# Folding the second layer's query weights into its key, position and bias tables, in a two-layer cross-attention kernel

## The chip, the cores and the metric

The kernel runs on the eight cores of one Trainium2 chip. Each core takes 8 of the 64 batches and shares nothing with the others. The metric is the device time of the slowest core, in microseconds (us).

## The reference, cut to what matters

Layer 0 is a cross-attention with 16 query heads, 4 key heads, rotary positions and a gated MLP; the change leaves its arithmetic alone. Layer 1 takes its output x1 (128 rows of 128 per batch) and the context (77 rows of 128):

```python
q = einsum('bqh,hnd->bqnd', x1, Wq)
k = einsum('bch,hnd->bcnd', context, Wk)
v = einsum('bch,hnd->bcnd', context, Wv)
r = einsum('brh,hnd->brnd', position_encoding, Wr)
ac = einsum('bqnd,bcnd->bnqc', q + content_bias, k)
bd = _rel_shift(einsum('bqnd,brnd->bnqr', q + position_bias, r), 77)
ef = einsum('bqnd,snd->bnqs', q + segment_bias, segment_encoding)
ef = where(segment_matrix, ef[..., 1:], ef[..., :1])
probs = softmax((ac + bd + ef) / sqrt(64) - 1e30 * content_mask)
attn = einsum('bnqc,bcnd->bqnd', probs, v)
out = layernorm(attn @ Wo + x1), then relu MLP, then layernorm
```

Every product of q is a product of x1 Wq with a table, so it may be written as x1 times (Wq table), where the table is k, r or a segment vector.

## The kernel before

Every engine's program is written out by hand, step by step, in `step0(t)` and `step1(s)`; an engine goes through its program strictly in order and semaphores order it against the others. `step0(t)` runs for t = -3 to 8. In step t TensorE transposes batch t's probabilities (L433) and weighs values, transposes the rotated queries of batch t+1 (L412), forms its scores in two halves (L422), runs MLP parts of batches t-1 and t-2 (L457, L465, L476) and projects batch t+2 (L85 to L87, products of three F32R matmuls of high and low parts). VectorE adds the mask to each half (L1062), ScalarE takes the exponentials of each half (L821), VectorE sums and divides (L1071, L1075). Layer 1 lags by `LAG = 9` steps and runs batch by batch in `step1(s)`.

What layer 1 needs is slipped into those steps:

- `relative_positions` and `position_biases` (L369) form the tables R (all heads by 204 positions) and position_bias R in steps -1 to 2, and `segment_weights` (L379) the segment columns in step -1.
- `project_keys` (L355) forms the keys of two batches at a time in steps 0, 1, 11 and 13; ScalarE evicts them (L849) into KT1, one head to each half of the partitions and zeros in the other.
- `project_q1` (L496) forms the queries of batch t-3 in step t, eight fp32 matmuls of 128 columns into two PSUM banks; VectorE evicts both (`evict_q1`, L1173) into QT1, batches innermost (stride 4).
- `positions` (L513) forms x1's products with R in 16 pieces, 32 queries of each of 4 batches at a time, fp32 with 216 columns; 8 of them at step 6 (the first group of 4 batches), the others around step 10. VectorE and ScalarE evict them (L1180, L888); SP stores them to DRAM and loads them skewed, which is the relative shift; GpSimd adds the mask table (L1444), and VectorE adds the segment term (L1186).
- `scores1` (L545) multiplies QT1 with KT1, two fp32 halves of four matmuls a batch, and VectorE adds T (L1197).

All the slipped-in pieces share PSUM banks 3, 4 and 5. `layer_out(t)` waits until layer 0's MLP has left them, and `pieces_out()` until every piece issued so far has been evicted:

```python
def pieces_out():
    reach("rb_out", g["rb_out"], issued["r"])
    reach("key_out", g["key_out"], issued["key"])
    reach("q_out", e["q_out"], issued["q"])
    ...
```

## Time and profile before

| | |
|---|---|
| median of 3 runs | 349.7 us (348.62 to 349.81) |
| profiled execution, its own time | 349.07 us |
| its span, slowest core (core 4) | 347.2 us |
| spans of the eight cores | 344.3 to 347.2 us |
| TensorE / VectorE / ScalarE / GpSimd busy | 85% / 70% / 61% / 38% |
| mean granted TensorE clock, by core | 0.946 to 0.957 |

The span is what the profiler sees between the first and the last instruction; the execution's own time is 1.9 us longer. A granted clock of 1.00 is 2.4 GHz, one of 0.5 is 1.2 GHz. Busy shares are means over a start (loads and weight preparation, to about 38 us), eight like steps of layer 0, a passage with the position products, eight like steps of layer 1, and a tail. Each "x" counts instructions; an fp32 matmul issues two.

### The profile page before, as it was taken

How to read it: one execution, taken by the hardware profiler on the slowest of the kernel's cores; microseconds unless marked ns; L12 is line 12 of the kernel's file. 1: busy time of each engine (PE TensorE's matmuls, PEld its weight loads, DVE VectorE, ACT ScalarE, POOL GpSimd, SP SyncE). 2: the span in 40 equal slices, each digit the busy share in tenths (PEclk: the TensorE clock that was granted, in tenths of full speed). 3: DMA queues.
4: the chain of work that ended last, by engine and by line, in shares of the span. 5: the costliest groups of instructions: out<-in, count | busy, mean ns of one | idle time of the engine just before them, and what ended most of it. 6: DMA issues, size and time to landing. Idle time of an engine off the chain costs nothing.

```text
span 347.2 us, 6056 instructions; the slowest of 8 cores (344.3 to 347.2 us)
## 1 busy us (share of the span) xinstructions
PE 295.6 (85%) x2048; PEld 256.9 (74%) x2048; DVE 242.0 (70%) x440; ACT 213.4 (61%) x594; POOL 131.0 (38%) x115
## 2 busy tenths in 40 slices
PE   0886988989898989859788997999998989898873
PEld 0675766858596969559685997888898879797863
DVE  3797397686888888876614878573765784868654
ACT  3488797887858585921624135654778577674841
POOL 0627044271818182830006306051242644445031
PEclk9987698999999999969899898999999999999998
DMA  7996010101026100000635300222450303000000
GB/s 160 279 309 153 0 32 2 32 0 32 3 84 166 46 1 9 0 8 28 268 133 185 100 3 0 102 102 116 192 202 2 107 3 110 0 9 9 3 8 25
DMA packets 14934, 26.23 MB, mean 76 GB/s; under 512 B 5507, under 2 KB 10680, under 8 KB 14776
## 3 DMA queue, kind: packets, MB, share of 16 engines
q1 hardware_dynamic: 14904, 25.84, 23.3%
q8 instruction: 17, 0.28, 0.3%
...
## 4 chain that ended last, share of the span: by engine, by line
PE 57%; DVE 18%; ACT 14%; issue 7%; DMA 1%; SPq 1%; POOL 1%; DVEq 0%; POOLq 0%; ACTq 0%
PE ps L545 9%; ACT P L821 8%; PE ps L513 6%; PE ps L422 5%; PE ps L465 5%; PE ps L568 4%; PE ps L496 4%; PE ps L433 4%; DVE RS L1071 3%; PE ps L355 3%; DVE P L1075 2%; PE ps L476 2%; PE ps L85 2%; DVE QB L1083 2%; DVE T L1095 2%
## 5 line engine op out<-in xcount | busy, mean ns | idle before, releaser
L821 ACT ACTIVATE P<-P,MX 128x77 f32<-128x77 f32 x256 | 67.5, 355 | 0.7 <-DVE MX L1201 0.7
L433 PE MATMUL ps<-ident,P 128*77 128x128 f32 x256 | 35.9, 286 | 15.4 <-DVE P L1075 15.2
L773 ACT COPY PT<-ps 77x512 f32<-77x512 f32 x64 | 34.0, 587 | 18.4 <-PE ps L433 18.4
L433 PEld LDWEIGHTS ps<-ident,P 128*77 128x77 f32 x256 | 29.3, 152 | 19.4 <-DVE P L1075 18.8
L1438 POOL TENSOR_TENSOR T<-segf,DS 128x1232 f32<-128x1232 f32 x8 | 18.1, 2266 | 60.8 <-DVE QT L1211 60.8
L1071 DVE TENSOR_REDUCE RS<-P 128x8 f32<-128x616 f32 x32 | 25.3, 791 | 20.1 <-ACT P L821 20.0
L1075 DVE TENSOR_TENSOR P<-P,RS 128x616 f32<-128x616 f32 x32 | 30.7, 958 | 1.1
L782 ACT COPY AT<-ps 128x512 f32<-128x512 f32 x32 | 18.7, 588 | 19.5 <-PE ps L568 13.2
L1197 DVE TENSOR_TENSOR P<-ps,T 128x616 f32<-128x616 f32 x16 | 12.7, 796 | 23.8 <-PE ps L545 23.8
L1448 POOL TENSOR_TENSOR rs<-ve,halfneg 128x1 f32<-128x1 f32 x16 | 13.9, 881 | 33.4 <-DVE ve L1237 33.4
L1379 POOL TENSOR_TENSOR T<-QE,rope_q 128x1024 f32<-128x1024 f32 x7 | 19.2, 2742 | 11.2 <-ACT QE L830 11.2
L1444 POOL TENSOR_TENSOR BD<-BD,WM 128x1232 f32<-128x1232 f32 x8 | 21.4, 2675 | 2.2 <-DMA BD<-bd_scratch 2.2
L1414 POOL TENSOR_TENSOR rs<-ms,halfneg 128x1 f32<-128x1 f32 x8 | 4.8, 602 | 46.1 <-DVE ms L1118 46.1
L888 ACT COPY ev<-ps 128x432 f32<-128x432 f32 x16 | 8.2, 520 | 21.4 <-PE ps L513 21.4
L1062 DVE TENSOR_TENSOR P<-ps,MK 128x616 f32<-128x616 f32 x16 | 12.7, 796 | 12.1 <-PE ps L422 12.0
L422 PE MATMUL ps<-KT,QT 128*128 128x154 f32 x128 | 20.5, 314 | 0.8 <-ACT KT L790 0.8
L412 PEld LDWEIGHTS ps<-ident,T 128*128 128x128 f32 x64 | 8.8, 168 | 15.4 <-DVE T L1095 13.8
L422 PEld LDWEIGHTS ps<-KT,QT 128*128 128x128 f32 x128 | 19.0, 205 | 1.4 <-ACT KT L790 1.2
L412 PE MATMUL ps<-ident,T 128*128 128x128 f32 x64 | 11.1, 330 | 8.2 <-DVE T L1095 8.2
L496 PE MATMUL ps<-x1T,wq 128*128 128x128 f32 x128 | 17.4, 294 | 0.9 <-DVE HT L1104 0.9
L465 PE MATMUL ps<-HNT,wgu 128*128 128x128 f32 x128 | 17.3, 293 | 0.8 <-ACT x1T L800 0.4
L465 PEld LDWEIGHTS ps<-HNT,wgu 128*128 128x128 f32 x128 | 16.8, 207 | 1.6 <-issue 0.6
...
## 6 DMA issues: line engine op xcount, KB each, us to landing
...
```

Of the source, the lines that this page charges most:

```text
L412: mm = nc.tensor.transpose(ps[:, 6 + k, (c % 4) * S:(c % 4 + 1) * S], QA[:, 2 * c:2 * c + 2, :].rearrange("q u d -> q (u d)"), ident[:, :])
L422: mm = nc.tensor.matmul(ps[:, S_BANKS[2 * k + i // 2], (i % 2) * 2 * C:(i % 2 + 1) * 2 * C], QT0[:, 4 * k + i, :], KT0[:, k, :, :].rearran ...
L433: mm = nc.tensor.transpose(ps[0:C, S_BANKS[n], (slot % 4) * S:(slot % 4 + 1) * S], P[:, slot, :], ident[:, :])
L465: mm = nc.tensor.matmul(ps[:, 3 + k // FC, k % FC * S:(k % FC + 1) * S], wgu[:, k * 128:(k + 1) * 128], HNT[:, :], start=True, stop=True)
L496: mm = nc.tensor.matmul(ps[:, banks[k], i * S:(i + 1) * S], t["wq1"][:, c * 128:(c + 1) * 128], x1T[:, b, :], start=True, stop=True)
L513: mm = nc.tensor.matmul(ps[:, banks[i // 2], (i % 2) * 2 * CW:(i % 2 + 1) * 2 * CW], QT1[group][:, 4 * k + i, GS * tile:GS * (tile + 1), : ...
L545: mm = nc.tensor.matmul(ps[:, S_BANKS[2 * k + i // 2], (i % 2) * 2 * C:(i % 2 + 1) * 2 * C], QT1[f // GB][:, 4 * k + i, :, f % GB], KT1[:, ...
L773: nc.scalar.copy(PT[:, 4 * n:4 * n + 4, :], ps[0:C, S_BANKS[n], :].rearrange("c (n q) -> c n q", n=4)).then_inc(s["pt_out"], 1)
L821: last = nc.scalar.activation(P[:, n, :], P[:, n, :], ACT.Exp, bias=MX[:, n:n + 1])
L1071: nc.vector.tensor_reduce(RS[:, h], P[:, h, :], AX.X, ALU.add).then_inc(s["sum_ready"], 1)
L1075: nc.vector.tensor_tensor(P[:, h, :], P[:, h, :], bcast_last(RS[:, h], C), ALU.mult).then_inc(s["p_normed"], 1)
L1444: nc.gpsimd.tensor_tensor(BD[p][:, :, 0:C], BD[p][:, :, 0:C], WM[:, :, :], ALU.add).then_inc(e["bd_masked"], 1)
```

## The change

Wk and Wq are multiplied once, head by head, into a 128x128 matrix each (`fold_heads`, one group of four heads in each of steps 0 to 3), and these with the context of all 8 batches into folded keys (`fold_keys`, four heads in each of steps 1 to 4, F32R in three products per group of batches, 308 columns each). Wq R takes the place of R (`fold_positions`, four pieces in step 0). Scores and positions then multiply x1 itself: scores in fp32 with 308 columns, positions in F32R with high and low parts of x1 and 432 columns. The content bias, which was added to q, becomes a row per batch and head (`content_biases` in step 1, 16 small DMAs on SP, a copy and a subtraction in step 2), added by a second F32R matmul in `scores1` with a selecting matrix `pick`. `project_q1` and `evict_q1` go, and so do `project_keys` and its evictions in steps 0, 1, 11 and 13. The division by sqrt(64) is put on Wq's transpose, on GpSimd in step -1 (`scale_queries`; before it was VectorE's, on Wq, in step 1). GpSimd also forms x1's low parts (`low_of_x1`) and ScalarE copies x1 a second time for its high parts. Columns of x1 in a position piece are ordered by batch first, so that the store to DRAM takes 32 neighbouring partitions and not every fourth.

```diff
-Q1_BANKS = {B - 3: (0, 1), B - 2: (6, 7), B - 1: (4, 3)}
...
-KB = 4
-KEY_STEPS = {0: 0, 1: 1, LAG + 2: 2, LAG + 4: 3}
-KEY_PIECES = CC // 2
+FOLD_STEPS = {t: range(4 * (t - 1), 4 * t) for t in range(1, 5)}
+ROWS = 64
...
-                                 ev[tile % 2][k:128:GB, :, :].rearrange("s n c -> s (n c)")).then_inc(stored[tile % 2], 16)
+                                 ev[tile % 2][GS * k:GS * (k + 1), :, :].rearrange("s n c -> s (n c)")).then_inc(stored[tile % 2], 16)
...
+                if step == 1:
+                    sp.wait_ge(g["beta_out"], 1)
+                    sp.wait_ge(g["rows_zero"], 1)
+                    for b in range(B):
+                        for k in range(2):
+                            sp.dma_start(WM[32 * k + b:32 * k + b + 1, :, :], beta[:, b, :]).then_inc(g["rows_in"], 16)
...
+            def fold_positions(j, step):
+                layer_out(step)
+                pieces_out()
+                pe.wait_ge(g["qw_scaled"], 1)
+                pe.wait_ge(g["rb_out"], CC // 2)
+                for k in range(2):
+                    c = 2 * j + k
+                    for u in range(2):
+                        mm = nc.tensor.matmul(ps[:, 4 + u, k * J:(k + 1) * J], t["wqT"][half(u), c, :], RS[half(u), c, :],
+                                              start=True, stop=True)
+                mm.then_inc(g["rp_ready"], 1)
+                issued["rp"] += 1
...
+            def fold_heads(j, step):
+                layer_out(step)
+                reach("hnt_out", a["hnt_out"], step)
+                pieces_out()
+                for k in range(2):
+                    c = 2 * j + k
+                    for u in range(2):
+                        mm = nc.tensor.matmul(ps[:, 4 + u, k * H:(k + 1) * H], t["wkT"][half(u), c, :], t["wqT"][half(u), c, :],
+                                              start=True, stop=True)
...
+            def fold_keys(n, step):
+                layer_out(step)
+                pieces_out()
+                for group in range(GROUPS):
+                    mm = product_of_parts(nc, ps[:, 4 + group, 0:GB * C], [x[:, n % 4, :] for x in As],
+                                          [x[:, GB * group:GB * (group + 1), :].rearrange("p b c -> p (b c)") for x in cxs])
+                mm.then_inc(g["key_ready"], 1)
+                issued["key"] += 1
+            def content_biases():
...
+                    mm = nc.tensor.matmul(ps[0:NH, 4 + group, 0:GB * C], BW[:, :],
+                                          ctxT[:, GB * group:GB * (group + 1), :].rearrange("p b c -> p (b c)"), start=True, stop=True)
...
+                pe.wait_ge(g["qw_scaled"], 1)
...
+                for c in range(CC):
+                    nc.tensor.matmul(ps[:, 2, 272 + 2 * c:272 + 2 * c + 2], t["wkT"][:, c, :], cbB[:, c, :], start=True, stop=True)
...
+                    if k == FC:
+                        pieces_out()
...
-                    pe.wait_ge(e["q_out"], 2 * GB * (group + 1))
-                for i in range(4):
-                    mm = nc.tensor.matmul(ps[:, banks[i // 2], (i % 2) * 2 * CW:(i % 2 + 1) * 2 * CW],
-                                          QT1[group][:, 4 * k + i, GS * tile:GS * (tile + 1), :].rearrange("p s b -> p (s b)"),
-                                          RB[:, 4 * k + i, :, window(tile)], start=True, stop=True)
+                    pe.wait_ge(e["x1_split"], GB * (group + 1))
+                for i in range(2):
+                    h = 8 * k + 4 * i
+                    mm = product_of_parts(nc, ps[:, banks[i], 0:4 * CW].rearrange("p (n c) -> p n c", n=4),
+                                          [x[:, group, tile, :] for x in x1s], [x[:, h:h + 4, window(tile)] for x in Rs])
...
-                for i in range(4):
-                    mm = nc.tensor.matmul(ps[:, S_BANKS[2 * k + i // 2], (i % 2) * 2 * C:(i % 2 + 1) * 2 * C],
-                                          QT1[f // GB][:, 4 * k + i, :, f % GB],
-                                          KT1[:, 4 * k + i, f % KB, :, :].rearrange("p u c -> p (u c)"), start=True, stop=True)
+                for i in range(2):
+                    h = 8 * k + 4 * i
+                    bank = ps[:, S_BANKS[2 * k + i], 0:4 * C].rearrange("p (n c) -> p n c", n=4)
+                    nc.tensor.matmul(bank, x1T[:, f, :], KT1[f // GB][:, h:h + 4, f % GB, :], start=True, stop=False)
+                    mm = nc.tensor.matmul(bank, pick[:, f, :], rows[:, h:h + 4, :], start=False, stop=True)
...
+                heads = FOLD_STEPS.get(t, ())
+                if t == 0:
+                    fold_positions(0, t)
...
+                for n in heads[0:1]:
+                    fold_keys(n, t)
...
-                if active(t - 3) and t < LAG:
-                    project_q1(t - 3, t)
...
+                if t == 0:
+                    fold_positions(1, t)
+                if t == 2:
+                    pieces_out()
+                    position_biases((3,), 4)
+                for n in heads[1:2]:
+                    fold_keys(n, t)
...
+                if t == 0:
+                    fold_positions(2, t)
+                    fold_positions(3, t)
+                for n in heads[2:4]:
+                    fold_keys(n, t)
+                if t == 1:
+                    content_biases()
...
+                if t + 1 in FOLD_STEPS:
+                    fold_heads(t, t)
...
+                group, k = m // GB, m % GB
+                nc.scalar.copy(x1s[0][:, group, :, GS * k:GS * (k + 1)], ps[:, 3, 0:S].rearrange("p (t q) -> p t q", t=TILES))
...
+            def folded_positions_high(j):
+                act.wait_ge(g["rp_ready"], j + 1)
+                for u in range(2):
+                    last = nc.scalar.copy(Rs[0][:, 4 * j + u:4 * j + 4:2, :], ps[:, 4 + u, 0:2 * J].rearrange("p (n j) -> p n j", n=2))
...
+            def evict_keys(n):
+                act.wait_ge(g["key_ready"], n + 1)
+                nc.scalar.copy(KT1[0][:, n, :, :], ps[:, 4, 0:GB * C].rearrange("p (b c) -> p b c", b=GB)).then_inc(g["key_out0"], 1)
...
-            def evict_q1(b):
-                for k in range(2):
-                    dve.wait_ge(e["q_ready"], 2 * b + k + 1)
-                    bank = Q1_BANKS.get(b, (4, 5))[k]
-                    nc.vector.tensor_tensor(QT1[b // GB][:, 4 * k:4 * k + 4, :, b % GB], ps[:, bank, :].rearrange("p (n q) -> p n q", n=4),
-                                            bcast_last(cbs[:, 4 * k:4 * k + 4], S), ALU.add).then_inc(e["q_out"], 1)
+            def folded_positions_low(j):
+                dve.wait_ge(g["rp_high"], j + 1)
+                for u in range(2):
+                    heads = slice(4 * j + u, 4 * j + 4, 2)
+                    last = nc.vector.tensor_tensor(Rs[1][:, heads, :], ps[:, 4 + u, 0:2 * J].rearrange("p (n j) -> p n j", n=2),
+                                                   Rs[0][:, heads, :], ALU.subtract)
...
+            def scale_queries():
+                pool.wait_ge(w_in["projections"], 16 * len(LOADS["projections"]))
+                nc.gpsimd.tensor_scalar(t["wqT"][:, :, :], t["wqT"][:, :, :], SCALE, None, ALU.mult).then_inc(g["qw_scaled"], 1)
...
+            def low_of_x1(m):
+                pool.wait_ge(a["x1t_out"], m + 1)
+                group, k = m // GB, m % GB
+                nc.gpsimd.tensor_tensor(x1s[1][:, group, :, GS * k:GS * (k + 1)], x1T[:, m, :].rearrange("p (t q) -> p t q", t=TILES),
+                                        x1s[0][:, group, :, GS * k:GS * (k + 1)], ALU.subtract).then_inc(e["x1_split"], 1)
...
+                    scale_queries()
...
+                if active(t_ - 2):
+                    low_of_x1(t_ - 2)
+                if t_ == 6:
+                    pick_rows()
```

The PSUM banks 4 and 5 take all new pieces. Each waits in `pieces_out()` for the evictions of the one before: a folded position's `rp_split` and a folded head's `a_split` come from VectorE's subtraction, which waits for ScalarE's copy; a folded key's `key_out0` is ScalarE's and `key_out1` VectorE's.

GpSimd, end of step -1, before. `QE`, `KS` and `KA` are rotary work of layer 0; QT1b is where PB's columns lay.

```order
L1379 TENSOR_TENSOR T<-QE,rope_q 128x1024 [waits l0_qt_ready,l0_q_out]
L1390 TENSOR_TENSOR KA<-KS,rope_k 77x256 [waits l0_k_roped,l0_kt_ready,l0_kv_out]
L1391 TENSOR_TENSOR KR<-KS,rope_k 77x4x32
L1392 TENSOR_TENSOR KR<-KS,rope_k 77x4x32
L1394 TENSOR_TENSOR KA<-KA,KR 77x256 [waits l0_k_parts]
L1419 TENSOR_TENSOR QT1b<-dsb,small 128x8 [waits pr_zeroed,pr_small_ready]
L1420 TENSOR_TENSOR QT1b<-small,dse 128x8
```

The same place after the change; `ev` holds Wq's transpose there.

```order
L1460 TENSOR_TENSOR T<-QE,rope_q 128x1024 [waits l0_qt_ready,l0_q_out]
L1471 TENSOR_TENSOR KA<-KS,rope_k 77x256 [waits l0_k_roped,l0_kt_ready,l0_kv_out]
L1472 TENSOR_TENSOR KR<-KS,rope_k 77x4x32
L1473 TENSOR_TENSOR KR<-KS,rope_k 77x4x32
L1475 TENSOR_TENSOR KA<-KA,KR 77x256 [waits l0_k_parts]
L1505 TENSOR_SCALAR ev<-ev 128x1024 [waits in_projections]
L1500 TENSOR_TENSOR KT<-small 128x8 [waits pr_zeroed,pr_small_ready]
L1501 TENSOR_TENSOR KT<-small,dse 128x8
L1572 MEMSET WM 64x1232
```

The scaling (L1505) is new behind the rotation of the keys, and a memset at the end.

TensorE, end of step -1, before: `ps<-dseB,QT1b` are the segment weights, `ps<-ident,P` the transposes of step 0's probabilities.

```order
L342 MATMUL ps<-pos,ev 128x204 [waits pr_pb_out,pr_rb_out,in_relative]
L342 MATMUL ps<-pos,ev 128x204
L379 MATMUL ps<-dseB,QT1b 128x2 [waits in_projections,pr_dseb_ready,l0_kv_out]
L379 MATMUL ps<-dseB,QT1b 128x2 x7
L433 MATMUL ps<-ident,P 77x128 [waits l0_q_out,l0_p_normed]
L433 MATMUL ps<-ident,P 77x128 x7
```

The same place after the change, where `ps<-dseB,ev` and `ps<-cbB,ev` are those weights and the content bias' and `ps<-ident,P` is as before.

```order
L354 MATMUL ps<-pos,KT 128x204
L426 MATMUL ps<-dseB,ev 128x2 [waits in_projections,pr_qw_scaled,pr_dseb_ready,l0_kv_out]
L426 MATMUL ps<-dseB,ev 128x2 x7
L428 MATMUL ps<-cbB,ev 128x2 x8
L482 MATMUL ps<-ident,P 77x128 [waits l0_q_out,l0_p_normed]
L482 MATMUL ps<-ident,P 77x128 x7
L482 MATMUL ps<-ident,P 77x128 [waits l0_p_normed]
```

The wait for the scaling (`pr_qw_scaled`) is new ahead of the transposes, and so are eight matmuls (L428).

TensorE, step 3, before: transposes of batch 4's queries and keys, then the queries of layer 1, then the scores of layer 0.

```order
L412 MATMUL ps<-ident,T 128x128 x3
L405 MATMUL ps<-ident,KA 128x77 [waits l0_k_roped,l0_kv_out]
L405 MATMUL ps<-ident,KA 128x77
L496 MATMUL ps<-x1T,wq 128x128 [waits l0_x1t_out,l0_hnt_out,pr_qw_scaled,l0_xp_ready,l0_ht_ready]
L496 MATMUL ps<-x1T,wq 128x128 x7
L422 MATMUL ps<-KT,QT 128x154 [waits l0_at_out,l0_qt_out,l0_kt_out]
L422 MATMUL ps<-KT,QT 128x154 x3
```

The same place after the change.

```order
L461 MATMUL ps<-ident,T 128x128 x3
L454 MATMUL ps<-ident,KA 128x77 [waits l0_k_roped,l0_kv_out]
L454 MATMUL ps<-ident,KA 128x77
L82 MATMUL ps<-ctxT_part_low,A_part_high 128x308 [waits l0_xp_ready,l0_ht_ready]
L83 MATMUL ps<-ctxT_part_high,A_part_low 128x308
L84 MATMUL ps<-ctxT_part_high,A_part_high 128x308
L82 MATMUL ps<-ctxT_part_low,A_part_high 128x308
L83 MATMUL ps<-ctxT_part_high,A_part_low 128x308
L84 MATMUL ps<-ctxT_part_high,A_part_high 128x308
L471 MATMUL ps<-KT,QT 128x154 [waits l0_at_out,l0_qt_out,l0_kt_out]
L471 MATMUL ps<-KT,QT 128x154 x3
L82 MATMUL ps<-ctxT_part_low,A_part_high 128x308 [waits pr_key_out1,pr_key_out0]
```

A folded key (L82 to L84, twice) stands before the first half of the scores, the next waits for its two evictions; two more follow the second half.

## Rows read from the trace of the kernel before

**Rows 1.** The page, part 1: busy us (share of the span), instructions of each engine.
```profile
PE 295.6 (85%) x2048; PEld 256.9 (74%) x2048; DVE 242.0 (70%) x440; ACT 213.4 (61%) x594; POOL 131.0 (38%) x115
```

**Rows 2.** Busy time by stretch: start:end, length; PE PEld DVE ACT POOL; clock, DMA share, GB/s.
```profile
19.00:38.00 19.00, 15.69 (x71) 11.52 (x72) 15.23 (x27) 14.78 (x43) 8.11 (x10) 0.70 0.65 183
...
102.20:119.90 17.70, 16.09 (x121) 13.62 (x120) 15.12 (x25) 12.32 (x36) 9.12 (x8) 1.00 0.48 139
...
262.80:277.50 14.70, 13.41 (x108) 12.25 (x108) 10.94 (x26) 9.59 (x31) 7.65 (x5) 1.00 0.20 64
277.50:294.20 16.70, 15.41 (x123) 14.23 (x123) 10.90 (x26) 12.85 (x38) 7.64 (x5) 1.00 0.17 59
```

**Rows 3.** Timeline of steps 3 and 4: start us, length us, engine, line, operands, [idle before].
```profile
106.30 0.79 DVE L1071 TENSOR_REDUCE RS<-P 128x8 f32<-128x616 f32 x1 [1.28 <-ACT P L821]
...
111.61 1.09 PE L412 MATMUL ps<-ident,T 128*128 128x128 f32 x8 [0.43 <-DVE T L1095]
...
113.13 2.05 PE L496 MATMUL ps<-x1T,wq 128*128 128x128 f32 x16 [0.29 <-DVE HT L1104]
...
115.02 2.26 PE L422 MATMUL ps<-KT,QT 128*128 128x154 f32 x16
...
116.37 0.80 DVE L1062 TENSOR_TENSOR P<-ps,MK 128x616 f32<-128x616 f32 x1
...
118.55 0.27 ACT L800 COPY x1T<-ps 128x128 f32<-128x128 f32 x1 [0.85 <-PE ps L477]
118.58 0.39 PE L86 MATMUL ps<-wq_high,XS_low 128*128 128x512 f32 x1
...
118.71 2.11 ACT L821 ACTIVATE P<-P,MX 128x77 f32<-128x77 f32 x8
...
118.81 0.39 PE L87 MATMUL ps<-wq_high,XS_high 128*128 128x512 f32 x1
...
124.00 0.80 DVE L1071 TENSOR_REDUCE RS<-P 128x8 f32<-128x616 f32 x1 [1.28 <-ACT P L821]
```

**Rows 4.** Timeline of steps -1 and 0, GpSimd, then TensorE.
```profile
27.85 2.36 POOL L1379 TENSOR_TENSOR T<-QE,rope_q 128x1024 f32<-128x1024 f32 x1 [0.91 <-ACT QE L830]
...
32.34 1.05 POOL L1394 TENSOR_TENSOR KA<-KA,KR 77x256 f32<-77x256 f32 x1
...
26.68 1.95 PE L379 MATMUL ps<-dseB,QT1b 128*128 128x2 f32 x16 [0.46 <-ACT VA L838]
...
32.01 1.99 PE L433 MATMUL ps<-ident,P 128*77 128x128 f32 x8 [2.44 <-DVE P L1075]
...
37.54 1.97 PE L412 MATMUL ps<-ident,T 128*128 128x128 f32 x8
```

**Rows 5.** Groups by line and form, TensorE: busy us, mean ns, idle before.
```profile
L513 PE MATMUL ps<-RB,QT1a 128*128 128x216 f32 x64 | 14.0, 380 | 2.2 <-DVE ev L1180 2.2
...
L369 PE MATMUL ps<-QT1b,ones 64*128 64x206 f32 x32 | 3.9, 359 | 1.7 <-ACT BD L881 1.4 <-DVE HT L1104 0.3
```

**Rows 6.** Groups by line and form, VectorE, then ScalarE.
```profile
L1180 DVE COPY ev<-ps 128x432 f32<-128x432 f32 x14 | 8.4, 604 | 9.8 <-PE ps L513 9.8
...
L888 ACT COPY ev<-ps 128x432 f32<-128x432 f32 x16 | 8.2, 520 | 21.4 <-PE ps L513 21.4
```

**Rows 7.** Timeline of steps 6 and 7.
```profile
158.57 9.15 PE L513 MATMUL ps<-RB,QT1a 128*128 128x216 f32 x48
...
169.92 4.80 PE L513 MATMUL ps<-RB,QT1a 128*128 128x216 f32 x16 [2.20 <-DVE ev L1180]
...
190.62 3.80 DVE L1186 TENSOR_TENSOR T<-T,BD 128x1232 f32<-128x1232 f32 x1 [1.30 <-POOL T L1438]
```

**Rows 8.** Timeline of the second layer, step 12.
```profile
273.57 0.78 DVE L1197 TENSOR_TENSOR P<-ps,T 128x616 f32<-128x616 f32 x1
...
275.12 2.11 PE L545 MATMUL ps<-KT,QT1b 128*128 128x154 f32 x8
...
277.37 0.80 DVE L1197 TENSOR_TENSOR P<-ps,T 128x616 f32<-128x616 f32 x1 [2.18 <-PE ps L545]
```

246 lines of the change are left out of this document (127 added, 119 removed).

## The prediction

> **What bounds the kernel now.** I read the page's shares first: TensorE is busy 295.6 of 347.2 us, no other engine above 242 [rows 1]. A kernel at 85% of TensorE gains by fewer products only where TensorE does not wait anyway, so I read the stretches next. A steady step of layer 0 (106.30 to 124.00, 17.7 us from one second sum to the next) holds 16.09 us of TensorE, with VectorE at 15.12; a step of layer 1 holds 13.41 of 14.70 [rows 2, 3]. The granted clock is 1.00 in both and 0.70 only in the start, where TensorE waits. So in both layers a microsecond added to TensorE's program, or a wait put into it, is a microsecond of step, and one removed comes back only if VectorE and ScalarE can follow. Third, the timeline of one step shows the order that this rests on: queries' transposes at 111.61, layer 1's queries at 113.13, scores at 115.02, the mask at 116.37, first exponentials at 118.71 [rows 3].
>
> **Prices.** An fp32 instruction of 128 columns takes 2.05/16 = 0.13 us, one of 154 columns 2.26/16 = 0.14; F32R with 512 columns goes every 0.23 us (118.58 to 118.81), so 0.45 ns a column [rows 3]. No row shows F32R under 512 columns; I take the same rate: 0.14 us for 308 columns, 0.83 for a folded key of six. Evictions: 432 columns take 0.60 on VectorE and 0.52 on ScalarE [rows 6], so about 0.47 and 0.42 for 308, and 0.57 and 0.50 for the 408 of a folded position. Four fp32 matmuls of 206 columns on 64 partitions take 3.9/4 = 0.97 [rows 5], which is a folded position. A handover between engines costs some 0.2 (0.29 and 0.43 in rows 3).
>
> **Steps -1 and 0: +7.2.** The scaling of Wq's transpose now stands on GpSimd behind the rotation of the keys, which ends at 32.34 + 1.05 = 33.39 [rows 4]; no row shows it there. Bounds: 0.7 (two copies of 432 columns on VectorE, scaled down a little) and 2.36 (a product of 1024 columns on GpSimd [rows 4]); I take 1.5, nearer to GpSimd's row, with one input in place of two. The segment weights, 16 instructions in 1.95 us at 26.68 [rows 4], wait for it and become 32; I take about 6 us for them, because TensorE has then waited about 6 us and the stretch already has a clock of 0.70 [rows 2]. The probabilities' transposes, whose second half starts at 32.01, stand behind: they start near 40.5, and the queries' transposes at 44.7 and not at 37.54 [rows 4].
>
> **Step 0: +6.7.** Four folded positions go through banks 4 and 5 one at a time: 0.97 on TensorE, two copies of 0.50, two subtractions of 0.57, 3.1 each. ScalarE has all four copies ahead of its first exponentials. From the transposes to these it was 7.0 us and becomes 1.5 + 3 x 3.2 + 2.0 + 0.6 = 13.7.
>
> **Steps 1 to 4, folded keys: +18.4.** Step 3 as the pattern: four keys are 4 x 0.83 = 3.3 us where the queries took 2.05 [rows 3], +1.3. Key 2 waits for VectorE's eviction of key 1, which stands behind mask and maximum of the first half (0.8 each [rows 3]), and key 3 for that of key 2, behind those of the second half: 1.3 us each. ScalarE's first exponentials stand behind all four, TensorE's down projection and next projections too: +3.9 in steps 3 and 4. Step 1 had a key projection before: +3.2. Step 2 also has its two position biases apart (0.97 and an eviction of 0.9 each): +7.4.
>
> **Steps 0 to 3, folded heads: +7.4.** Eight fp32 instructions, then copies of 0.75 on ScalarE, ahead of the second exponentials, then 0.8 on VectorE, for which the second half of gate and up waits: 0.75 + 1.1 = 1.85 a step.
>
> **Steps 5 to 8: -2.1.** Without the queries step 5 gains only 0.7 of 2.05, since the first exponentials wait for the copy of x1 (0.27, now twice) behind the down projection [rows 3]. At step 6, pieces of 9.15/6 = 1.5 us, later 4.80/2 = 2.4, become 6 x 432 x 0.45 ns = 1.2 [rows 7]; with the first queries gone, -3.2. GpSimd's low part of x1 stands ahead of the first masked positions and waits for batch 5's x1: +1.8. The queries of batch 4 lie beside the chain of store, load, GpSimd and VectorE (190.62 [rows 7]) and cost nothing now; were that chain shorter, 1.3 more would show.
>
> **Layer 1: -19.** Queries of the last three batches 3 x 1.9 = 5.6. Scores: a half of eight instructions takes about 1.95 (2.11 from its first start to its modelled end [rows 8]), and would take two fp32 matmuls of 308 columns (0.51 each) and two F32R (0.14), 1.3. The second half counts whole, since VectorE waits 2.18 for it, the first half, where it waits for nothing, by half [rows 8]: 8 x 0.63 x 1.5 = 7.6. Second group of positions 8 x 0.4 = 3.2. Keys: the step that projects them is 16.70 long against 14.70 [rows 2], twice: 3.9. That makes 20.3; I take 19, as VectorE has 10.9 us of 14.7 in a chain of its own. Bounds 15 (first halves and half of the positions hidden) and 24 (everything shows).
>
> **Sum.** +7.2 + 6.7 + 18.4 + 7.4 - 2.1 - 19 = +18.6 on the profiled execution's 349.07 (its span is 347.2; the median of the runs is 349.7, 0.6 above it): **368 us**. TensorE's own busy time falls by about 15 us all the same. Other edits lie beside work: the 16 small DMAs of the content bias wait on SP in step 1 behind no load that is due within 17 us; were they late, the load of the mask table in step 3 would wait, and that wait has room until step 6. The second copy of x1 (0.27) and pick's 2 us on GpSimd lie where those engines idle (GpSimd 9.12 of 17.70 [rows 2]); without that idle time eight times 0.5 would come on top.
>
> A rule to be weighed here: a row shows VectorE's sum with the positions at 3.80 us beside GpSimd work [rows 7]. By the Trainium skill's SBUF — State Buffer, section on the shared port pair, a GpSimd operation and a VectorE operation with two SBUF inputs exclude each other for their whole length, so GpSimd's new work (about 8 us in all) would delay such VectorE operations by up to 4 us; the row agrees with it, and by it the sum would be nearer to 371.
>
> **Rivals.**
> 1. *The clock falls, too.* The new waits leave TensorE idle for a good part of steps 0 to 4, and the stretch in which it is idle most has a clock of 0.70 [rows 2]. If each of steps 0 to 3 runs some 4 us of products at half clock, that is 2 us a step more: 376. For it: idle shares of a third would be like those of the start. Against: single waits stay under 3 us, and steps with 1.6 us of waits have 1.00. The Trainium skill, TensorE: Matmul & The Clock Gate, section The HAM clock gate, says that only an idle array is put back to 1.2 GHz; by it 376 rather than 368 would stand if the waits of step 0 join up. Chance 0.20.
> 2. *The other side: the folds cost only TensorE's own time.* If TensorE goes on to other products while pieces are evicted, the folds add no waits: scaling 3, positions 3.9, keys 1.3 each in steps 3 and 4 and 4.6 in steps 1 and 2 together, heads 4 x 0.9: 17.7 in place of 39.7, and with -2.1 and -19 to -21 the kernel takes 344 to 346. It decides where the folds' loss is below 19 us. For it: the shared banks are emptied in 0.4 to 0.5 us. Against: the order of the instructions puts the next key directly behind, and VectorE has its masks in between. Chance 0.08.
> 3. *Short F32R products run at a lower rate.* If 308 and 432 columns with their strides take the fp32 time (0.28 for 308), keys cost 16 x 0.8 more and the gain of the positions goes: 385. For it there is only that no row shows one; against it that the 512-column ones show an even pitch. Chance 0.05.
> 4. *In between*, losses and gains cancel: 348 to 351.5. Chance 0.05.
>
> **How the numbers follow.** The forecast has 0.62 (its own range 357 to 379: up to 5 us less from the key waits, 5 more from layer 1; up to 5 more from evictions behind other work, 4 less from layer 1, 2 from scaling). The predicted time is the likeliest, 368. The range 354 to 381 takes in rival 1 and leaves out rivals 2 to 4. A measurement of this kernel can tell about 0.5% (1.75 us) from no change. Faster has rival 2's 0.08, same rival 4's 0.05, slower the other 0.87.
>
> **What would show it.** In the profile after: TensorE idle for 6 us or more in step -1 with GpSimd's scaling as what ended it; second sums of steps 1 to 4 some 21 to 27 us apart where they were 17.7 to 19.6; TensorE waits on key evictions of 1 to 1.5 us twice a step; steps of layer 1 near 13.7 us, without peaks for the keys; TensorE's busy time 280; clock 1.00 in steps 1 to 4 (rival 1: 0.8 or so). Wrong would be: key steps under 20 us, a layer 1 that stays at 14.7, or a six-product key of more than 1.2 us.

## The result

The changed kernel takes 403.1 us (median of 4 runs, 399.2 to 419.7) against 349.5 us: a ratio of 1.144, with a 95% interval of 1.140 to 1.149. It is slower, as forecast, but by 50 us and not by 19, outside the range of 354 to 381. Its profiled execution took 400.3 us, its span on the slowest core (core 7) is 398.5; the other cores lie between 386.6 and 397.9. In some executions the cores of one die run at a lower clock and take some per cent longer; all ratios, and all times and differences from here on, are those of the other executions (for the changed kernel 399.7 us), and where only one was left there is no ratio.

The page of the changed kernel, part 1 (against [rows 1]):

```profile
## 1 busy us (share of the span) xinstructions
PE 313.4 (79%) x1972; PEld 246.3 (62%) x1972; DVE 239.0 (60%) x449; ACT 212.9 (53%) x601; POOL 140.0 (35%) x127
```

TensorE's busy time rose by 18 us where the prediction had it fall by 15. It is 79% of a longer span: TensorE waits more than before, and its products take longer where its clock is lower.

Where the time went, read from the second sum of each step (L1131, was L1071) and from the second addition of each batch of layer 1 (L1266, was L1197), slowest core each. Step 3, for example, runs between these two rows of the timeline (start, length):

```profile
122.49 0.80 DVE L1131 TENSOR_REDUCE RS<-P 128x8 f32<-128x616 f32 x1 [1.15 <-ACT P L858]
...
145.91 0.80 DVE L1131 TENSOR_REDUCE RS<-P 128x8 f32<-128x616 f32 x1 [1.15 <-ACT P L858]
```

| stretch | before | after | difference | forecast |
|---|---|---|---|---|
| step 0 | 21.0 | 40.9 | +19.9 | +15.8 |
| step 1 | 19.6 | 24.7 | +5.1 | +5.1 |
| step 2 | 18.2 | 27.3 | +9.1 | +9.3 |
| step 3 | 17.7 | 23.4 | +5.7 | +5.8 |
| step 4 | 17.7 | 24.5 | +6.8 | +3.9 |
| step 5 | 17.7 | 17.3 | -0.4 | -0.7 |
| passage: steps 6 to 8 and batch 0 | 65.4 | 67.9 | +2.5 | -6.0 |
| batch 1 | 15.5 | 20.9 | +5.4 | -2.9 |
| batch 2 | 22.9 | 24.0 | +1.1 | -4.2 |
| batches 3 to 7 and the end | 101.8 | 98.0 | -3.8 | -8.7 |

(The forecast column puts the prediction's terms in their places: of its scores 0.95 for each batch, of its three queries two in the passage and one in batch 1, where the kernel before has them; its 1.3 us of caution on layer 1 is not spread.) The other cores of the two executions differ from this: before, the passage took 62.4 to 65.4 us and batch 1 15.4 to 17.3; after, 67.7 to 71.3 and 14.6 to 20.9. Steps 0 to 5 lost 7 us more than forecast. The rest of the table was to give back 22 and took 5.

**The start.** Timeline of steps -1 and 0, TensorE, then GpSimd (to [rows 4]):

```profile
37.11 3.54 PE L426 MATMUL ps<-dseB,ev 128*128 128x2 f32 x16 [9.63 <-POOL ev L1505]
40.52 3.55 PE L428 MATMUL ps<-cbB,ev 128*128 128x2 f32 x16
43.93 3.67 PE L482 MATMUL ps<-ident,P 128*77 128x128 f32 x16
...
34.20 2.77 POOL L1505 TENSOR_SCALAR ev<-ev 128x1024 f32<-128x1024 f32 x1
```

The scaling took 2.77 us, above the prediction's upper bound, and TensorE waited 9.6 for it; the 32 instructions of the segment weights and the content bias took 6.8, and the transposes started at 43.9.

**A step with four keys.** Timeline of step 3 (to [rows 3]):

```profile
128.66 1.09 PE L461 MATMUL ps<-ident,T 128*128 128x128 f32 x8
...
133.33 0.80 DVE L1125 TENSOR_REDUCE MX<-P 128x8 f32<-128x616 f32 x1
...
134.04 0.47 DVE L1238 COPY KT<-ps 128x308 f32<-128x308 f32 x1
...
134.66 0.38 PE L82 MATMUL ps<-ctxT_part_low,A_part_high 128*128 128x308 f32 x1 [0.40 <-DVE KT L1238]
...
135.25 0.80 DVE L1125 TENSOR_REDUCE MX<-P 128x8 f32<-128x616 f32 x1
...
135.96 0.47 DVE L1238 COPY KT<-ps 128x308 f32<-128x308 f32 x1
...
136.58 0.38 PE L82 MATMUL ps<-ctxT_part_low,A_part_high 128*128 128x308 f32 x1 [0.84 <-DVE KT L1238]
...
138.32 0.30 PE L506 MATMUL ps<-ident,HN 128*128 128x128 f32 x1 [0.66 <-DVE KT L1238]
...
140.09 2.11 ACT L858 ACTIVATE P<-P,MX 128x77 f32<-128x77 f32 x8
```

The third key (134.66) waits for VectorE's eviction of the second (134.04), which stands behind the maximum of the first half (133.33); the fourth (136.58) waits for the third's, which stands behind the maximum of the second half. TensorE idles 0.40 and 0.84 us there, and 0.66 more behind the fourth (138.32), where the prediction had 1.3 twice. The exponentials start 11.4 us after the queries' transposes (128.66), forecast 11.0.

**The passage.** Timeline before layer 1's first batch (to [rows 7]):

```profile
237.65 2.58 POOL L1541 TENSOR_TENSOR BD<-BD,WM 128x1232 f32<-128x1232 f32 x1
237.73 3.80 DVE L1255 TENSOR_TENSOR T<-T,BD 128x1232 f32<-128x1232 f32 x1 [8.38 <-POOL T L1535]
...
242.90 2.07 PE L527 MATMUL ps<-HT,wd 128*128 128x128 f32 x8 [5.62 <-DVE HT L1164]
...
247.06 3.79 PE L516 MATMUL ps<-HNT,wgu 128*128 128x128 f32 x16 [0.35 <-ACT HNT L847]
```

VectorE's sum takes 3.80 beside GpSimd's product, as it did before, and TensorE's down projection waits 5.6 us for what follows on VectorE. Then sixteen fp32 instructions take 3.79 us where sixteen like them (L516, at 233.45) take 2.05 at full clock.

**Stretches** (start:end, length; busy PE, PEld, DVE, ACT, POOL; clock, DMA share, GB/s), to [rows 2]; first the passage, batch 1 and batch 2 before, then six stretches after:

```profile
141.69:207.12 65.43, 54.83 (x342) 49.03 (x341) 41.94 (x57) 23.92 (x61) 16.99 (x12) 0.90 0.26 96
207.12:222.57 15.45, 13.48 (x101) 11.90 (x102) 10.88 (x15) 9.61 (x30) 5.37 (x2) 0.89 0.16 57
222.57:245.45 22.88, 22.33 (x146) 20.08 (x147) 13.63 (x24) 12.84 (x34) 5.85 (x4) 1.00 0.25 99
```

```profile
29.60:51.15 21.55, 14.04 (x57) 10.92 (x57) 7.28 (x8) 4.17 (x9) 8.68 (x9) 0.56 0.03 8
95.17:122.49 27.32, 21.16 (x152) 17.05 (x151) 17.46 (x31) 17.43 (x48) 8.65 (x9) 1.00 0.05 13
187.77:255.70 67.93, 48.51 (x256) 39.14 (x254) 34.21 (x50) 24.66 (x65) 20.55 (x17) 0.82 0.33 92
255.70:276.57 20.87, 17.38 (x80) 11.46 (x80) 10.72 (x13) 9.91 (x31) 6.96 (x3) 0.63 0.12 42
276.57:300.53 23.96, 23.34 (x129) 18.22 (x129) 12.90 (x25) 12.40 (x33) 5.86 (x4) 0.90 0.43 101
315.69:330.40 14.71, 13.38 (x105) 10.22 (x104) 10.83 (x25) 9.54 (x30) 7.65 (x5) 1.00 0.21 65
```

Batch 1's step has a granted clock of 0.63 where it was 0.89, batch 2's 0.90 where it was 1.00, the passage 0.82 where it was 0.90. A steady step of layer 1 is 14.71 where it was 14.70: the new scores gave nothing. On core 6, which is done 12 us earlier, the same two batches read:

```profile
252.48:267.11 14.63, 11.15 (x82) 7.51 (x81) 10.72 (x13) 9.32 (x30) 6.96 (x3) 1.00 0.18 61
267.11:288.67 21.56, 20.98 (x129) 15.96 (x129) 13.56 (x25) 12.93 (x34) 5.86 (x4) 1.00 0.48 114
```

The same instructions, so 6.2 and 2.4 us of the slowest core's time in these two are the clock's. Batch 1 took 20.0 to 20.9 us on six of the eight cores, 16.1 on core 4 and 14.6 on core 6.

### The profile page after: what moved, and what is told of

It reads as the page before. It is cut to its first block, busy times and chain, and to the rows that moved or that the text cites. A ratio compares the mean times of both kernels' runs of the same rounds, so it can differ in the third digit from the quotient of the medians.

```text
span 398.5 us, 5920 instructions; the slowest of 8 cores (386.6 to 398.5 us)
## 1 busy us (share of the span) xinstructions
PE 313.4 (79%) x1972; PEld 246.3 (62%) x1972; DVE 239.0 (60%) x449; ACT 212.9 (53%) x601; POOL 140.0 (35%) x127
## 4 chain that ended last, share of the span: by engine, by line
PE 49%; DVE 15%; ACT 15%; issue 11%; POOL 6%; DMA 2%; SPq 1%; POOLq 0%; DVEq 0%; ACTq 0%
ACT P L858 7%; PE ps L579 6%; PE ps L482 4%; PE ps L599 4%; PE ps L82 4%; PE ps L516 3%; PE ps L471 3%; PE ps L488 3%; PE ps L580 3%; PE ps L83 3%; PE ps L84 3%; DVE RS L1131 3%; DVE P L1135 2%; PE ps L527 2%; PE ps L500 2%
## 5 line engine op out<-in xcount | busy, mean ns | idle before, releaser
L1131 DVE TENSOR_REDUCE RS<-P 128x8 f32<-128x616 f32 x32 | 25.3, 792 | 32.4 <-ACT P L858 32.3
L482 PEld LDWEIGHTS ps<-ident,P 128*77 128x77 f32 x256 | 30.7, 157 | 15.2 <-DVE P L1135 14.7
L1266 DVE TENSOR_TENSOR P<-ps,T 128x616 f32<-128x616 f32 x16 | 12.7, 796 | 26.0 <-PE ps L580 25.8
L1135 DVE TENSOR_TENSOR P<-P,RS 128x616 f32<-128x616 f32 x32 | 27.6, 861 | 1.1
L471 PE MATMUL ps<-KT,QT 128*128 128x154 f32 x128 | 23.9, 344 | 4.1 <-ACT KT L825 4.1
L1460 POOL TENSOR_TENSOR T<-QE,rope_q 128x1024 f32<-128x1024 f32 x7 | 20.3, 2900 | 18.5 <-ACT QE L867 18.5
L579 PE MATMUL ps<-KT,x1T 128*128 128x308 f32 x64 | 25.9, 489 | 0.0
L471 PEld LDWEIGHTS ps<-KT,QT 128*128 128x128 f32 x128 | 21.3, 226 | 5.9 <-ACT KT L825 5.7
L516 PE MATMUL ps<-HNT,wgu 128*128 128x128 f32 x128 | 19.5, 309 | 7.0 <-DVE A_part_low L1232 5.7
L1490 POOL TENSOR_TENSOR XS_low<-XT,XS_high 128x128 fp32r<-128x128 f32 x8 | 3.6, 454 | 55.5 <-ACT XS_high L791 55.5
L516 PEld LDWEIGHTS ps<-HNT,wgu 128*128 128x128 f32 x128 | 17.6, 216 | 8.7 <-DVE A_part_low L1232 6.2
L1255 DVE TENSOR_TENSOR T<-T,BD 128x1232 f32<-128x1232 f32 x8 | 16.2, 2024 | 8.4 <-POOL T L1535 8.4
L932 ACT COPY ev<-ps 128x432 f32<-128x432 f32 x16 | 8.2, 520 | 20.1 <-PE ps L84 17.8
L608 PEld LDWEIGHTS ps<-wo,AT 128*128 128x128 f32 x128 | 17.1, 209 | 1.5 <-ACT AT L817 0.6
```

The lines of the kernel that those rows point to most:

```text
L471: mm = nc.tensor.matmul(ps[:, S_BANKS[2 * k + i // 2], (i % 2) * 2 * C:(i % 2 + 1) * 2 * C], QT0[:, 4 * k + i, :], KT0[:, k, :, :].rearran ...
L482: mm = nc.tensor.transpose(ps[0:C, S_BANKS[n], (slot % 4) * S:(slot % 4 + 1) * S], P[:, slot, :], ident[:, :])
L516: mm = nc.tensor.matmul(ps[:, 3 + k // FC, k % FC * S:(k % FC + 1) * S], wgu[:, k * 128:(k + 1) * 128], HNT[:, :], start=True, stop=True)
L579: nc.tensor.matmul(bank, x1T[:, f, :], KT1[f // GB][:, h:h + 4, f % GB, :], start=True, stop=False)
L1131: nc.vector.tensor_reduce(RS[:, h], P[:, h, :], AX.X, ALU.add).then_inc(s["sum_ready"], 1)
L1135: nc.vector.tensor_tensor(P[:, h, :], P[:, h, :], bcast_last(RS[:, h], C), ALU.mult).then_inc(s["p_normed"], 1)
```

## The experiments

The times below are medians; a ratio is to the kernel before on the same chip. The changed kernel again, unedited:

> The changed kernel unedited, on the chip of the three runs beside it, because its runs so far spread from 399 to 420 us: 398 to 404, with steps of layer 1 of 14.7 us.

401.2 us, steps of layer 1 of 14.72: it repeats. Batch 1 took over 20 us on five of its eight cores.

### The queries: were the last ones on the path?

```diff
-                    for i in range(4):
+                    for i in (range(4) if b < 4 else (3,)):
                         c = 4 * k + i
                         mm = nc.tensor.matmul(ps[:, banks[k], i * S:(i + 1) * S], t["wq1"][:, c * 128:(c + 1) * 128], x1T[:, b, :],
```

> Kernel before with one edit: of the queries of batches 4 to 7 only two of eight products each are formed, evictions and waits stay; the scores of these batches are left without their true queries. Theory (these products lie beside waits): no gain, 349 to 351, and up to 355 where the clock falls below the 0.90 that it has at 190 to 222. Rival, the recorded forecast (they lie on the path): 4 us faster, 345.

348.1 us, ratio 0.997 (0.995 to 0.999): three quarters of the last four batches' queries, some 6 us of products, are worth 1 us. The mean of the eight cores' spans fell by 2.4 us (342.6 from 345.0). The windows of the passage and of batch 1 on the slowest core (core 3):

```profile
138.86:202.31 63.45, 51.31 (x306) 45.22 (x304) 41.70 (x58) 23.90 (x61) 16.98 (x12) 0.89 0.27 99
202.31:220.10 17.79, 14.70 (x89) 12.79 (x90) 10.88 (x15) 9.31 (x29) 5.37 (x2) 0.71 0.14 49
```

As a mean of the cores the passage is 2.1 us shorter (61.7 against 63.9). So most of the 6 us lay beside waits, and some of it did not. Batch 1's 17.8 us at a clock of 0.71 are this core's alone: the seven others took 14.7 to 15.5, and in the kernel before three cores took 17.0 to 17.3. Whether these products also kept the clock up, this run does not show; the next one tests it in the changed kernel.

### The clock: does work in the waits bring it back?

```diff
+            def keep_busy(b, step):
+                banks = {B - 3: (0, 1), B - 2: (6, 7), B - 1: (4, 3)}.get(b, (4, 5))
...
+                        nc.tensor.matmul(ps[:, banks[k], i * S:(i + 1) * S], wgu[:, c * 128:(c + 1) * 128], x1T[:, b, :],
+                                         start=True, stop=True)
```

> Changed kernel with four idle products put in: where the kernel before had the queries of batches 4 to 7, TensorE multiplies x1 with the MLP's weights into the same banks, 64 instructions of 0.13 us in all, and nobody reads or evicts them. Theory (in the passage to layer 1 the queries lay beside waits for VectorE and GpSimd, and kept TensorE's clock up): the granted clock from 237 to 277 rises from 0.73 and 0.63 to 0.9 or more, and the time falls by 4 to 9 us, to 391 to 396, although 8 us of work are added. Rival 1 (the clock falls for another reason): clock as before, time the same or up to 2 us more. Rival 2, the recorded forecast (the last three queries lay on the path): 406.

395.7 us, ratio 1.136 (1.130 to 1.142), 4 us under the changed kernel with 8 us of useless work added; the intervals just overlap. On all eight cores batch 1's step is 14.6 us and batch 2's 21.5, so the clock came back there. The passage took 2.2 us more as a mean of the cores (71.1 against 68.9), probably because two of the four products stand behind its wait. Two products only, both ahead of step 8's wait for the down projection, and together with the next section's grouped scores:

> Changed kernel with the grouped scores (which alone gave steps of 13.95 us) and two idle products of 16 instructions, one in step 7 and one in step 8 ahead of the down projection for which TensorE waits; the two that stood behind that wait in e3_keep_busy are left out. Theory (the idle time before the first step of layer 1 halves TensorE's clock in it, and filling it costs nothing): passage 68 us and not 71, next step 14.6 and not 15.5 to 20.9, time 2 to 6 us less than grouped scores alone: 383 to 387. Rival (what kept the clock up were the two products behind the wait): 388 to 390.

392.4 us, 3 us more than grouped scores alone: a miss. Batch 1's step took 15.2 to 15.5 us on seven of eight cores in both, so there was little to win back; the mean of the cores' spans is the same in the two profiles (385.2 and 384.7), and the 3 us are the slowest cores' (step 0 took 41.4 us on one, batch 1 19.6 on another). So the clock came back in batch 1 by idle products (e3) and also by grouped scores without any. Why it falls in some kernels and on some cores these runs don't tell.

### The scores: why no gain?

Timeline of TensorE, one half of the scores of the changed kernel:

```profile
328.20 0.68 PE L579 MATMUL ps<-KT,x1T 128*128 128x308 f32 x2
328.81 0.41 PE L580 MATMUL ps<-beta_rows,wkv_parts 64*128 64x308 f32 x1
329.15 0.79 PE L579 MATMUL ps<-KT,x1T 128*128 128x308 f32 x2
329.86 0.40 PE L580 MATMUL ps<-beta_rows,wkv_parts 64*128 64x308 f32 x1
330.20 0.33 PE L558 MATMUL ps<-ident,x1T 128*128 128x128 f32 x1
```

A half takes 2.00 us. An fp32 product of 308 columns is followed after 0.61 and 0.71 us, an F32R one after 0.34, though F32R products of the same 308 columns follow each other every 0.14 in the folded keys.

```diff
+                for i in range(2):
+                    h = 8 * k + 4 * i
+                    nc.tensor.matmul(bank[i], x1T[:, f, :], KT1[f // GB][:, h:h + 4, f % GB, :], start=True, stop=False)
+                for i in range(2):
+                    h = 8 * k + 4 * i
+                    mm = nc.tensor.matmul(bank[i], pick[:, f, :], rows[:, h:h + 4, :], start=False, stop=True)
```

> Changed kernel with one edit: in each half of layer 1's scores both fp32 products come first, then both F32R products with pick. A half takes 2.00 us now (328.20 to 330.20 in the profile). Theory A (each change between fp32 and F32R keeps TensorE from loading weights ahead): one of two changes per half goes, the half takes 1.8, a step of layer 1 14.5 in place of 14.7, time 1 to 3 us less. Theory B (every product of this kind takes 0.34 and 0.65 wherever it stands): nothing, 400.

389.1 us, ratio 1.117 (1.114 to 1.121), and steps of 13.95. The same half:

```profile
329.26 1.20 PE L579 MATMUL ps<-KT,x1T 128*128 128x308 f32 x4
330.39 0.55 PE L582 MATMUL ps<-beta_rows,wkv_parts 64*128 64x308 f32 x2
330.87 1.97 PE L601 MATMUL ps<-PT,QE 77*64 77x128 f32 x32
```

1.61 us. Two fp32 products back to back take 1.13, two F32R ones 0.48: a change of kind costs, and taking out one change each way saves 0.39 us a half. Both halves' 0.39 came back in the step (14.72 to 13.95). Of the 12 us against the changed kernel's repeat, 6 are scores (0.78 for each of 8 batches). On the slowest cores batch 1 took 15.5 us and batch 2 20.8 where they took 20.9 and 24.1, which is 7 more beside the scores and mostly the clock; the passage took 2.8 of it back (70.5).

The products with `pick` taken out (the content bias' rows are then missing from the scores):

> Changed kernel without the F32R products with pick; the content bias' rows are left out of the scores. Theory (a half takes 2.00 because of them, where the forecast had 1.3): a half takes 1.3, steps of layer 1 13.7 in place of 14.7, time 6 to 9 us less. Rival (a step of layer 1 is bound by the chain through VectorE and ScalarE): halves shorter, steps 14.4 or more, time less than 3 us less.

383.6 us, ratio 1.100 (1.098 to 1.103). A half takes 1.13 us (311.58 to 312.71) and a step 13.46: the step gave back 1.26 of 1.74 us, close to the three quarters that the prediction had counted (in e4 it was all). So not the share was wrong but the price of a half: 2.00 us, 1.61 when grouped, and not 1.3.

### The scaling of Wq's transpose

First on VectorE in step -2, placed too early:

> Changed kernel (403 us, its profiled execution 400.3) with one edit: the division of Wq's transpose by 8 stands on VectorE in step -2, between the two divisions of the probabilities, and not on GpSimd behind the rotation of the keys. Theory (the scaling ends the wait of 9.6 us ahead of the segment weights): the weights start near 30 and not at 37.1, which is 7 us, and TensorE is idle less, so their 6.8 us shrink too; 390 to 393. Rival (the queries' rotation, which ends at 36.3 on VectorE, is what holds step 0): the second sum of step 0 moves by under 3 us, 398 to 400.

401.2 us. VectorE, strictly in order, waited 13 us for the load of the weights, so the start ended 12 us later; step 0 took 28.6 us and not 40.9 (slowest cores). One step later:

```diff
+                if t_ == -1:
+                    dve.wait_ge(w_in["projections"], 16 * len(LOADS["projections"]))
+                    nc.vector.tensor_scalar(t["wqT"][:, :, :], t["wqT"][:, :, :], SCALE, None, ALU.mult).then_inc(g["qw_scaled"], 1)
```

> The run before it put VectorE's scaling into step -2, where VectorE waited 13 us for the load of the weights, so the start was 12 us later and step 0 was 12 us shorter (28.6 us from sum to sum in place of 40.9). Here the scaling stands one step later, in step -1 ahead of its second division, where the weights are there. Theory (the scaling on GpSimd and what follows from it cost 12 us in step 0): second sum of step 0 near 58.5 and not 70.5, and the time 387 to 390. Rival (the loss reappears elsewhere, as the clock or as a later wait): 394 or more.

394.0 us, ratio 1.131 (1.128 to 1.134); step 0 took 31.7 to 35.0 on cores 0 to 3 and not the 29 expected. Timeline (core 0), GpSimd, VectorE, TensorE, then the same operation in the run before, where GpSimd was idle:

```profile
26.24 2.40 POOL L1463 TENSOR_TENSOR T<-QE,rope_q 128x1024 f32<-128x1024 f32 x1 [0.80 <-ACT QE L867]
26.36 2.84 DVE L1392 TENSOR_SCALAR ev<-ev 128x1024 f32<-128x1024 f32 x1
...
29.34 3.54 PE L426 MATMUL ps<-dseB,ev 128*128 128x2 f32 x16 [5.10 <-DVE ev L1392]
```

```profile
23.54 0.69 DVE L1392 TENSOR_SCALAR ev<-ev 128x1024 f32<-128x1024 f32 x1 [13.09 <-DMA ev<-in_wkT_dram]
```

0.69 us alone, 2.84 beside a GpSimd operation that ended at 28.64. By the Trainium skill (SBUF — State Buffer, section SBUF: two separate sides), of a GpSimd operation and a VectorE operation in a two-port mode the one that starts first holds a shared pair of ports for its whole length and the other waits. The rows agree: GpSimd started first, at 26.24, and VectorE's ended 0.56 us after it. On ScalarE, ahead of its second exponentials:

> Changed kernel with the scaling of Wq's transpose on ScalarE, in step -1 ahead of its second exponentials (VectorE's took 2.84 us beside GpSimd's rotation, and TensorE had waited 5.1 us for it). Theory (in step 0, 6 us of the loss are the wait for the scaling, and 3 more the segment weights at half clock after it): TensorE's wait ahead of the weights under 3 us, step 0 at 31 to 34 us in place of 40.9, step -1 1 us longer; 390 to 394. Rival (the wait moves to the queries of batch 0): 397 or more.

393.7 us, ratio 1.129 (1.121 to 1.137), step 0 at 28.2 to 30.2. The slowest core's rows:

```profile
25.87 1.05 ACT L1037 ACTIVATE ev<-ev 128x1024 f32<-128x1024 f32 x1
...
27.06 2.83 PE L427 MATMUL ps<-dseB,ev 128*128 128x2 f32 x16 [3.03 <-ACT ev L1037]
```

The wait is 3.0 us, and as a mean of the cores step 0 loses 8 us against before in place of 18. So one operation's place costs 10 us in step 0; the time fell by 7.5 against the repeat (its four executions: 4 to 10).

### The folded keys

```diff
-FOLD_STEPS = {t: range(4 * (t - 1), 4 * t) for t in range(1, 5)}
+FOLD_STEPS = {1: range(0, 2), 2: range(2, 4), 3: range(4, 6), 4: range(6, 8), 5: range(8, 12), 7: range(12, 14), 8: range(14, 16)}
+HEAD_STEPS = {0: 0, 2: 1, 4: 2, 5: 3}
```

> Changed kernel with the 16 folded keys put into more steps: two in each of steps 1 to 4, 7 and 8, four in step 5; folded heads in steps 0, 2, 4 and 5. Nothing is computed less. Theory (keys 2 and 3 of a step cost their waits for evictions, 1.3 us each, besides 0.83 of products, and in steps 7 and 8 TensorE idles): steps 1 to 5 take 100 to 104 us from sum to sum where they took 117.3, and steps 7 and 8 are no longer and keep the clock up; 382 to 387. Rival (the cost is the products' own time): 1 to 3 us less.

395.2 us, a single execution. Steps 1 to 5 took 110.5 us where they took 117.3, two fifths to a half of what was expected: step 4, with two keys and a folded head, took 18.9 us, but step 5 with four keys 25.3 (23.7 where the clock stayed at 1.00), and steps 2 and 3 stay long (23.7 and 22.0), step 3 without a head and at a clock of 0.92; no run tells why. The passage grew by 3.6. All edits together, with the last four keys in step 8:

> All four edits together: scaling on ScalarE, keys two in each of steps 1 to 4, four in step 5 and four in step 8 in TensorE's wait (there evicted by ScalarE alone), grouped scores, filled waits. Nothing of the result is left out. Theory (the losses are separate and add): 389 less 7 (start) less 7 (keys) less 3 (clock) = 372, 368 to 376. Rival (they stand in for each other): 378 or more. Neither theory has it below the kernel before.

387.7 us, ratio 1.111 (1.107 to 1.115): a miss, 372 was expected. Up to the sum of step 5 it gained (166.5 us on core 3, was 185.2), but the passage took 76.5 us on that core and up to 81.1 on others, and not 68. Timeline of step 8 on core 3: VectorE's last MLP product, ScalarE's evictions of the first two late keys, TensorE's idle product (L547) and the down projection (L530):

```profile
220.79 0.69 DVE L1200 TENSOR_TENSOR HT<-TH,ps 128x512 f32<-128x512 f32 x1
...
221.78 0.59 PE L84 MATMUL ps<-ctxT_part_low,A_part_high 128*128 128x308 f32 x1 [5.12 <-DVE HT L1200]
...
223.70 0.42 ACT L921 COPY KT<-ps 128x308 f32<-128x308 f32 x1 [9.09 <-PE ps L86]
...
226.49 0.42 ACT L921 COPY KT<-ps 128x308 f32<-128x308 f32 x1 [2.06 <-PE ps L86]
...
231.84 2.50 PE L547 MATMUL ps<-x1T,wgu 128*128 128x128 f32 x16
...
234.17 1.06 PE L530 MATMUL ps<-HT,wd 128*128 128x128 f32 x8
```

The first key starts when the MLP's product is done: banks 4 and 5 belong to the MLP until then, so the keys stood behind the wait that they were to fill. Behind that wait of 5.1 us the keys' instructions start every 0.26 us and not every 0.14, so at half clock, and each next key waits for the eviction of the one before. The four take 10.1 us (221.78 to 231.84) and the idle product 2.3 more, all ahead of the down projection. Two causes were left for the keys, the banks and ScalarE's order; the same keys in banks that layer 0 has left tell them apart. The idle products are left out as well:

```diff
+            def late_keys(n):
+                pe.wait_ge(a["pt_out"], 4 * B)
+                pe.wait_ge(a["at_out"], 2 * B)
...
+                    mm = product_of_parts(nc, ps[:, (0, 6)[n % 2] + group, 0:GB * C], [x[:, n % 4, :] for x in As],
```

> As e11_combined without the idle products, and the four keys of step 8 go into banks 0, 1, 6 and 7, which layer 0 has left, with no wait for the MLP. Cause A (the keys waited for banks 4 and 5): the passage from the last steady sum to the second addition of batch 0 takes 67 to 70 us, where e11_combined took 76.5, and the slowest core 372 to 378. Cause B (ScalarE's order): 74 or more, and the time stays at 384 to 388.

373.0 us, ratio 1.073 (1.067 to 1.080), passage 66.6 to 66.8 us on all cores. Timeline (L84 to L86 are the keys' products):

```profile
217.89 0.39 PE L84 MATMUL ps<-ctxT_part_low,A_part_high 128*128 128x308 f32 x1
...
218.74 3.82 DVE L1282 TENSOR_TENSOR T<-T,BD 128x1232 f32<-128x1232 f32 x1 [8.54 <-POOL T L1562]
...
219.03 1.59 ACT L1020 COPY KT<-ps 128x308 f32<-128x308 f32 x4 [2.94 <-PE ps L86]
...
221.04 1.58 ACT L1020 COPY KT<-ps 128x308 f32<-128x308 f32 x4 [0.42 <-PE ps L86]
```

The keys' products and all eight evictions now lie beside VectorE's sum of 3.82 us. ScalarE's order is unchanged, so it was not the cause: cause A, the banks and the waits that came with them. Of the 9.8 us that the passage gained, 2.3 are the idle product's by the rows of e11_combined, and 7.5 are left for the keys. Four more keys in step 7, and the spread of e6 with everything else:

> As e13, and keys 8 to 11 go from step 5 into step 7, in the same four banks; parts of eight heads are kept. Cause A: step 5 takes 19.5 us (its folded heads stay) in place of 23.5, the passage 68 to 72, and the time is 3 us under e13's, 369 to 375. Cause B: the passage grows by what step 5 gains or more, no gain over e13.

375.6 us against e13's 373.0: step 5 fell from 23.5 to 18.3, but the passage rose from 66.7 to 72.1. In step 7 the keys stand ahead of the down projection of batch 5: it starts 6.6 us after the weighing of values begins (210.14 to 216.71), where it was 1.9 in e13 (209.46 to 211.40), and GpSimd's masked positions wait for it. Of these two steps only step 8 has room.

> Scaling on ScalarE, grouped scores, the spread of e6 (two keys in each of steps 7 and 8, banks 4 and 5, before and behind the down projection) and the idle products of e10. Cause A: the passage takes 70 to 74 us, between e13's and e11's, time 376 to 382. Cause B: the same as e11_combined, 386 to 388.

380.7 us, as expected; the passage took 73.5 to 74.8 us where 70 to 74 was expected.

### The store

```diff
-                                 ev[tile % 2][GS * k:GS * (k + 1), :, :].rearrange("s n c -> s (n c)")).then_inc(stored[tile % 2], 16)
+                                 ev[tile % 2][k:128:GB, :, :].rearrange("s n c -> s (n c)")).then_inc(stored[tile % 2], 16)
```

> Changed kernel with one edit: x1's parts keep the four batches innermost, so the stores to DRAM take every fourth partition as before. Theory (neighbouring partitions make the store slower: it landed after 3.5 us where it was 2.6): ScalarE's wait for the store ahead of the fifth position piece falls from 4.2 to about 3 us, landing back at 2.6; 398. Rival (the store is bound by its bytes and by when it is issued): landing stays at 3.5, time within 1 us of 400.

401.0 us, a single execution, where the changed kernel's profiled one took 400.3: no gain in the time. The issue rows of both pages (KB, median us to landing), changed kernel and this run:

```profile
bd_scratch<-ev SPq DMA_DIRECT2D x32, 216.0 KB, 3.5
```

```profile
bd_scratch<-ev SPq DMA_DIRECT2D x32, 216.0 KB, 2.4
```

32 neighbouring partitions land after 3.5 us, every fourth partition after 2.4. ScalarE's wait for the store ahead of the fifth piece fell from 1.66 to 0.90 us (the 4.2 of the expectation is the distance from the fourth copy's start to the fifth's, which became 3.4), and the passage did not follow. The Trainium skill (SBUF — State Buffer, section Door 1: The DMA port swizzle) has partitions 0 to 31 on 8 of the 16 ports; worked out from its formula, each 32 neighbouring ones reach 8, and every fourth partition reaches all 16. The two rows agree.

## Why the prediction was wrong

- **Right:** the order of the folded keys' waits, and the totals of steps 1 to 3 (forecast and measured within 0.2 us each); the two keys of layer 1 (batches 3 and 5: 2.1 and 2.0 us); pieces of positions at 1.18 us; step 5. That the totals fit so closely is in part luck. TensorE's waits on key evictions were 0.40, 0.84 and 0.66 us and not 1.3 twice. Step 4, four keys and no head of its own, lost 5.2 us at full clock (22.9 us on cores 4 to 6) where 3.9 was forecast. A step 5 with a folded head and no keys took 18.3 us (e14) where it took 17.3 without: 1.0 and not 1.85.
- **Step 0, a term mis-sized (+15.8, measured +19.9):** the scaling took 2.77 us and not 1.5, and more than the bound of 2.36; GpSimd reached it 0.8 later, the weights took 6.8 and the transposes, at half clock, 3.7. With the scaling on ScalarE the step loses 8.
- **Step 4 (+3.9, measured +6.8):** 1.6 are the clock's (24.5 us at 0.95, 22.9 at 1.00); the other 1.3 are the term itself.
- **Layer 1's term failed (-19).** Without the keys' 4.1, which came as forecast, it gave back nothing on the slowest core; that layer 1 stays at 14.7 was a sign of being wrong that the prediction had named. "Queries of the last three batches 3 x 1.9 = 5.6": 6 us of such products were worth 1 us, 2.4 as a mean of the cores (e7). The prediction saw that the first of them lay beside the chain of GpSimd and VectorE and stopped there; the run fits a chain that runs on through the next ones. "Scores 7.6": the price of a product was taken from rows where like products follow each other, and in the kernel fp32 and F32R alternate: a half took 2.00 us and not 1.3 (e4, e5). "Positions 3.2": batch 2 gained 1.3 at full clock.
- **Rival 1 was right in kind and in the main wrong in place.** It had the lower clock in steps 0 to 3. Steps 1 to 4 stood at 0.95 to 1.00 on the slowest core (0.91 at the lowest on any); step 0 stood at 0.71, where it had been 0.76. The larger toll is where idle TensorE enters layer 1, 8.6 us on the slowest core. The prediction read that the clock was below 1.00 only in the start; the rows of the kernel before have 0.90 in the passage and 0.89 in batch 1. Products in the places of the removed queries bring the clock back on every core (e3), and this no term held. Grouped scores bring it back on most cores, too (e4), so the missing queries are not shown to be the only reason why it fell.

Together, against the forecast column, 34 us are missing: 4 in step 0 and 3 in step 4; further on 8.6 of clock, 7.6 of scores, 3 to 5 of queries and 2 of positions. The last 4 to 6, mostly in the passage, no run assigns; the passage's granted clock fell from 0.90 to 0.82, which may be part of them.
